# Splitting the selection bits between GpSimd and VectorE in a two-layer attention and FFN kernel

## The edit

Five masks select the value of a chunk in place of four. The masks of bit 0 and bit 1 stay on VectorE as bitwise operations; GpSimd makes the other three as comparisons of the index with 4, 8 and 12, and the last two predicated copies use the comparisons with 8 and 12. The masks of odd chunks have a buffer of their own, which lies over the landing place of the QKV weights of layer 1, so that load waits for the last select. The QKV weights of layer 0 are loaded and split in two pieces, query-key and value. The causal mask is added by four products of 64 rows in place of two of 128. The expert rows are ordered so that the last rows of each expert lie in 16 partitions of every remaining tile, the three products and their copy (CB) go, and three DMAs spread the weights. ScalarE has one exponential ahead of its first step. All orders of steps are new.

```diff
-BITS = 4
+BITS = 5
+BITS_BY = ("dve", "dve", "pool", "pool", "pool")
 PAIRS = LUT // 2
-SELECTS = ((0, 1, 1), (2, 3, 1), (4, 5, 1), (0, 2, 2), (6, 7, 1), (4, 6, 2), (0, 4, 3))
-SELECT_AFTER = (0, 0, 0, 2, 0, 5, 6)
+SELECTS = ((0, 1, 1), (2, 3, 1), (4, 5, 1), (0, 2, 2), (6, 7, 1), (0, 4, 3), (0, 6, 4))
+SELECT_AFTER = (0, 0, 0, 2, 0, 4, 6)
 
 
...
-PIECES = [("qkv0", "act", "dve"), ("wo0", "act", "dve"), ("qkv1", "act", "dve"),
+PIECES = [("qk0", "act", "dve"), ("v0", "act", "dve"), ("wo0", "act", "dve"), ("qkv1", "act", "dve"),
...
     "sp": """
-        LOAD:qkv0 LOAD:wo0 STK:0:0 STK:0:1 STK:0:2 STK:0:3 LOAD:qkv1 NM:0:0 NM:0:1 STK:1:0 STK:1:1 STK:1:2 STK:1:3
...
+        XL:0 LOAD:qk0 IDENT LUT IDX:0 IDX:1 MASKS XL:1 LOAD:v0 IDX:2 LOAD:wo0 STK:0:0 IDX:3 STK:0:1 STK:0:2 STK:0:3
+        NM:0:0 NM:0:1 STK:1:0 STK:1:1 STK:1:2 STK:1:3 LOAD:dn1_1 NM:1:0 LOAD:qkv1 NM:1:1 LOAD:dn1_2 LOAD:gu1_0
+        LOAD:dn1_0 LOAD:gu1_1 LOAD:gu1_2 ROPE LOAD:gu1_4 LOAD:gu1_6 LOAD:gu1_3 LOAD:dn1_5 LOAD:dn1_6 LOAD:dn1_4
...
     "dve": """
-        LNS:0 BIT:0:0 DIFF BIT:0:1 LNN:0 BIT:0:2 BIT:0:3 SELECT:0:0 X:0 LO:qkv0 BIT:1:0 SELECT:0:1 LNS:1 SELECT:0:2
-        SELECT:0:3 SELECT:0:4 QK:0 SELECT:0:5 SELECT:0:6 LNN:1 BIT:1:1 BIT:1:2 SELECT:1:0 SELECT:1:1 SELECT:1:2 X:1
...
+        LNS:0 LNN:0 DIFF BIT:0:0 LO:qk0 BIT:0:1 X:0 BIT:1:0 BIT:1:1 LNS:1 SELECT:0:0 SELECT:0:1 QK:0 SELECT:0:2
+        SELECT:0:3 SELECT:0:4 SELECT:0:5 LO:v0 SELECT:0:6 LNN:1 SELECT:1:0 SELECT:1:1 SELECT:1:2 BIT:2:0 X:1
+        SELECT:1:3 SELECT:1:4 MAX:0:0 MAX:0:1 MAX:0:2 SELECT:1:5 MAX:0:3 MAX:0:4 SELECT:1:6 MAX:0:5 MAX:0:6 BIT:2:1
+        BIT:3:0 SELECT:2:0 SELECT:2:1 MAX:0:7 QK:1 SELECT:2:2 SELECT:2:3 SELECT:2:4 SELECT:2:5 SELECT:2:6 BIT:3:1
...
     "pool": """
-        LNS:0 LNS:1 WLO:0 WLO:1 WLO:2 H:0:0 H:0:1 H:0:2 H:0:3 H:1:0 H:1:1 WLO:3 H:1:2 H:1:3 LO:gu1_0 H:0:4 H:0:5
...
+        LNS:0 BIT:0:2 BIT:0:3 LNS:1 BIT:0:4 BIT:1:2 BIT:1:3 WLO:0 BIT:1:4 BIT:2:2 BIT:2:3 WLO:1 BIT:2:4 WLO:2 H:0:0
+        BIT:3:2 H:0:1 BIT:3:3 H:0:2 H:0:3 H:1:0 BIT:3:4 H:1:1 WLO:3 H:1:2 H:1:3 LO:dn1_1 H:0:4 H:0:5 LO:dn1_0
+        LO:gu1_1 LNS:2 LO:gu1_0 H:1:4 LO:gu1_2 H:1:5 ROT:2 H:2:0 LNS:3 H:2:1 H:2:2 LO:gu1_3 LO:gu1_4 LO:gu1_5
...
-            return bit0b[:, 0:WIDTH[c]] if bit == 0 and c % 2 else bits[:, bit, 0:WIDTH[c]]
+            if c % 2:
+                return bitsQ[:, bit - 1, 0:WIDTH[c]] if bit else bit0b[:, 0:WIDTH[c]]
+            return bits[:, bit, 0:WIDTH[c]]
+
+        def bit_ready(eng, c, bit):
+            e = BITS_BY[bit]
+            eng.wait_ge(bits_done[e], BITS_NTH[e][c, bit] + 1)
+
+        def bits_free(eng, c):
+
+            if c >= 2:
+                eng.wait_ge(select_done, len(SELECTS) * (c - 1))
 
...
+                elif name == "qkv1":
+                    sp.wait_ge(select_done, len(SELECTS) * N_CHUNKS)
...
-                    sp.wait_ge(comb_rows_done, r - B + 1)
-                    sp.dma_start(comb_kept[r - B], comb_rows).then_inc(comb_in_dram, 16)
+                    unit_read(sp, ("CT", r, None))
+                    sp.dma_start(comb_kept[r - B], comb_rows[:, :]).then_inc(comb_in_dram, 16)
                 elif kind == "SPREAD":
 
-                    sp.wait_ge(comb_in_dram, 16 * (r - B + 1))
-                    sp.wait_ge(qk_lo, 1)
+                    if j == 0:
+                        sp.wait_ge(comb_in_dram, 16 * (r - B + 1))
+                        sp.wait_ge(qk_lo, 1)
+                    done = TS + NE // 2 * (j + 1) if j < 2 else NF[1]
                     if r > B:
-                        sp.wait_ge(weighted, TE * (r - B))
-                    sp.dma_start(combB[:, 0:NE, :], comb_kept[r - B].partition_broadcast(P)).then_inc(comb_spread, 16)
+                        sp.wait_ge(weighted, TE * (r - B - 1) + done - TS)
+                    if j < 2:
+                        part = slice(NE // 2 * j, NE // 2 * (j + 1))
+                        sp.dma_start(combB[:, part, :], comb_kept[r - B, part].partition_broadcast(P))\
+                            .then_inc(comb_spread[j], 16)
+                    else:
+                        sp.dma_start(combB[:, NE, :], comb_kept[r - B].unsqueeze(1).broadcast_to([NE, EPART, S]))\
+                            .then_inc(comb_spread[j], 16)
...
-                elif kind == "CB":
-
-                    banks_free(pe, s)
-                    if r == B:
-                        pe.wait_ge(esel_loaded, 16)
-                    unit_read(pe, ("CT", r, None))
-                    for x, t in enumerate(range(NE, TE)):
-                        mm = pe.matmul(banks(s)[:, x // 2, (x % 2) * S:(x % 2 + 1) * S], esel(t),
-                                       combT[0:40, :], start=True, stop=True)
...
-                    for r2 in range(2):
-                        diag = banks(("MAX", r, j))[:, r2, :].rearrange("p (a c) -> p a c", c=P)[:, 0:4:3, :]
-                        mm = pe.matmul(diag, identb[:, :], maskb[:, 0:1, :].broadcast_to([P, 2, P]), start=False,
-                                       stop=True, skip_group_check=True)
+                    for half in range(2):
+                        for r2 in range(2):
+                            rows = slice(HALF_P * r2, HALF_P * (r2 + 1))
+                            diag = banks(("MAX", r, j))[HALF_P * half:HALF_P * (half + 1), r2, :]\
+                                .rearrange("p (a c) -> p a c", c=P)[:, 0:4:3, HALF_P * half:]
+                            mm = pe.matmul(diag, eyeb[rows, :], maskb[rows, 0, 0:HALF_P * (2 - half)].unsqueeze(1)
+                                           .broadcast_to([HALF_P, 2, HALF_P * (2 - half)]), start=False, stop=True,
+                                           skip_group_check=True)
                     mm.then_inc(unit_ready, 1)
...
                 elif kind == "STM":
 
-                    for r2 in range(2):
-                        diag = banks(("ST", r, j))[:, r2, P:3 * P].rearrange("p (a c) -> p a c", c=P)
-                        mm = pe.matmul(diag, identb[:, :], maskb[:, 1:2, :].broadcast_to([P, 2, P]), start=False,
-                                       stop=True, skip_group_check=True)
+                    for half in range(2):
+                        for r2 in range(2):
+                            rows = slice(HALF_P * r2, HALF_P * (r2 + 1))
+                            diag = banks(("ST", r, j))[HALF_P * half:HALF_P * (half + 1), r2, P:3 * P]\
+                                .rearrange("p (a c) -> p a c", c=P)[:, :, 0:HALF_P * (half + 1)]
+                            mm = pe.matmul(diag, eyeb[rows, :], maskb[rows, 1, HALF_P * (1 - half):].unsqueeze(1)
+                                           .broadcast_to([HALF_P, 2, HALF_P * (half + 1)]), start=False, stop=True,
...
+            act.wait_ge(neg_half_set, 1)
+            act.activation(rsum[:, :], negh[:, :], ACT.Exp)
...
-                    act.copy(comb_rows, banks(s)[0:NE, 0, 0:S]).then_inc(comb_rows_done, 1)
-                    act.copy(combT[0:40, :], banks(s)[0:40, 0, 0:S]).then_inc(comb_hi, 1)
-                elif kind == "CB":
-                    unit_filled(act, s)
-                    wait(act, weighted, TE * (r - B))
-                    act.wait_ge(qk_lo, 1)
-                    act.copy(combB[:, NE:TE, :].rearrange("p a b -> p (a b)"),
-                             flat2(banks(s)[:, :, :])[:, 0:(TE - NE) * S]).then_inc(read_out(s), 1)
+                    act.copy(comb_rows[:, :], banks(s)[0:NE, 0, 0:S]).then_inc(read_out(s), 1)
                 elif kind == "NM":
...
                 elif kind == "BIT":
                     dve.wait_ge(idx_loaded[r], 16)
-                    if j == 0:
-                        wait(dve, value_done, PAIRS * (r - 1))
-                    else:
-                        wait(dve, select_done, len(SELECTS) * r)
+                    bits_free(dve, r)
                     dve.tensor_scalar(bit_of(r, j), idx_of(r), 1 << j, None, ALU.bitwise_and)\
-                        .then_inc(bits_done, 1)
+                        .then_inc(bits_done["dve"], 1)
                 elif kind == "SELECT":
 
...
+                if kind == "BIT":
+                    pool.wait_ge(idx_loaded[r], 16)
+                    bits_free(pool, r)
+                    pool.tensor_scalar(bit_of(r, j), idx_of(r), 4.0 * (j - 1), None, ALU.is_ge)\
+                        .then_inc(bits_done["pool"], 1)
...
-                    if j == TS:
-                        pool.wait_ge(comb_spread, 16 * (r - B + 1))
-                    elif j == TS + NE:
-                        unit_read(pool, ("CB", r, None))
-                    pool.tensor_tensor(hb[:, g % 2, :], hb[:, g % 2, :], combB[:, j - TS, :], ALU.mult).then_inc(weighted, 1)
+                    if (j - TS) % (NE // 2) == 0:
+                        pool.wait_ge(comb_spread[(j - TS) // (NE // 2)], 16 * (r - B + 1))
+                    pool.tensor_tensor(hb[:, g % 2, :], hb[:, g % 2, :], combB[:, min(j - TS, NE), :], ALU.mult).then_inc(weighted, 1)
...
 
```

(84 more changed lines are left out.)

136 lines of the change are left out of this document (44 added, 92 removed).

## What the kernel has to compute

```python
x = L0_attn_x                                   # (16, 256, 256)
xn = _layernorm(x)
x = x + L0_attn(xn) + L0_ffn(xn)                # both read the same xn
xn = _layernorm(x)
x = x + L1_attn(xn) + L1_ffn(xn)
# L0_attn, L1_attn: 16 heads of 16, causal softmax; L1 turns q and k by RoPE first
# L0_ffn: the weights are looked up in a table of 16 values
w = lut[idx]                                    # idx in 0..15; gate, up (688, 256), down (256, 688)
h = silu(xn @ lut[gate_idx].T) * (xn @ lut[up_idx].T); out = h @ lut[down_idx].T
# L1_ffn: 8 experts (176 wide), the top 2 by softmax(xn @ gate_w.T) weigh them, and one shared expert (352 wide)
comb = (one_hot(topk_i, 8) * topk_p[..., None]).sum(axis=1)
y = einsum("enc,ne->nc", expert_outputs, comb) + shared(xn)
```

## Where the time went without the edit

| what | value |
|---|---|
| time, median of 3 runs | 221.61 us (221.17 to 221.72) |
| profiled execution, its time | 221.16 us |
| profiled execution, span of the slowest core | 219.2 us |
| spans of the 8 cores | 216.0 to 219.2 us |
| TensorE busy | 191.8 us (87%) |
| VectorE busy | 159.5 us (73%) |
| ScalarE busy | 131.1 us (60%) |
| GpSimd busy | 95.2 us (43%) |

### Profiler output for the unedited kernel

The page is one execution under the profiler, slowest core; times in us unless marked ns, Lnnn a source line. Parts: engine busy times, 40 slices in busy tenths (PEclk is TensorE's granted clock), DMA queues, the critical chain, the costliest instruction groups (busy, mean ns, idle before and its releaser), DMA issues.

```text
span 219.2 us, 4589 instructions; the slowest of 8 cores (216.0 to 219.2 us)
## 1 busy us (share of the span) xinstructions
PE 191.8 (87%) x1706; PEld 164.8 (75%) x1706; DVE 159.5 (73%) x314; ACT 131.1 (60%) x224; POOL 95.2 (43%) x97
## 2 busy tenths in 40 slices
PE   0376399998999999989998999899999999999993
PEld 0366387685588977779997778778869988889993
DVE  2389998999999998367599654986387674544663
ACT  0699981988998857856637512537623635654040
POOL 5104014310441337363964995674981144343220
PEclk9999757999999999999999999999999999999999
DMA  4860456602653001999503576002653005000001
GB/s 107 245 217 0 67 95 104 171 4 38 106 88 62 4 0 13 252 263 320 168 21 54 91 240 142 7 3 43 103 95 56 3 2 194 2 0 3 28 20 48
DMA packets 10276, 19.05 MB, mean 87 GB/s; under 512 B 2560, under 2 KB 3984, under 8 KB 10000
## 3 DMA queue, kind: packets, MB, share of 16 engines
q1 hardware_dynamic: 10176, 18.68, 35.9%
q0 software_dynamic: 80, 0.10, 0.2%
HBM read 11.87 MB, written 0.54 MB: 57 GB/s over the span
## 4 chain that ended last, share of the span: by engine, by line
PE 51%; DVE 18%; issue 4%; ACT 2%; SPq 2%; DMA 1%; POOL 1%; DVEq 0%
PE gu L565 5%; PE gu L566 5%; PE gu L567 5%; PE acc L565 4%; DVE values L879 4%; PE pv L681 4%; PE acc L567 3%; PE acc L566 3%; DVE mx L984 3%; PE pairb L655 3%; PE paira L655 2%; PE paira L627 2%; SPq L502 2%; DVE mx L983 2%; PE pv L684 1%
## 5 line engine op out<-in xcount | busy, mean ns | idle before, releaser
L879 DVE COPY_PREDICATED values<-bits,values 128x1024 f32<-128x1024 uint16 (+1 forms) x28 | 38.0, 1387 | 1.5 <-ACT values L776 1.0
L565 PE MATMUL gu<-xT,wG 128*128 128x256 f32 x112 | 32.6, 291 | 0.1
L566 PE MATMUL gu<-xT,wG 128*128 128x256 f32 x112 | 31.6, 282 | 0.0
L567 PE MATMUL gu<-xT,wG 128*128 128x256 f32 x112 | 31.5, 281 | 0.0
L1059 POOL TENSOR_TENSOR hs<-hb,hs 128x256 fp32r<-128x256 f32 (+1 forms) x18 | 16.2, 903 | 30.4 <-ACT hs L855 30.3
L855 ACT CAST hs<-hb 128x256 fp32r<-128x256 f32 (+1 forms) x40 | 16.1, 406 | 19.5 <-POOL hb L1089 9.5
L1089 POOL TENSOR_TENSOR hb<-hb,combB 128x256 f32<-128x256 f32 x22 | 16.5, 754 | 23.2 <-DVE hb L1022 22.3
L1027 DVE TENSOR_TENSOR hs<-hb,hs 128x256 fp32r<-128x256 f32 x22 | 11.5, 528 | 18.2 <-ACT hs L855 18.2
L1015 DVE SCALAR_TENSOR_TENSOR th<-th,gu 128x256 f32<-128x256 f32 (+1 forms) x40 | 16.5, 413 | 10.4 <-ACT th L846 10.2
L776 ACT ACTIVATE values<-bits,lut,lutd 128x1024 f32<-128x1024 uint16 x16 | 18.7, 1231 | 7.1 <-DVE bits L871 5.4
L565 PEld LDWEIGHTS gu<-xT,wG 128*128 128x128 f32 x112 | 21.1, 188 | 1.2 <-DVE hb L1022 0.6
(11 more groups left out here) (192 smaller groups left out, 579.3 us busy)
## 6 DMA issues: line engine op xcount, KB each, us to landing
stk<-split SPq DMA_DIRECT2D x96, 64.0 KB, 2.4
rawG<-w_lin SPq DMA_DIRECT2D x7, 512.0 KB, 11.4
rawA<-w_lin SPq DMA_DIRECT2D x8, 256.0 KB, 5.1
combB<-comb_kept SPq DMA_DIRECT2D x2, 1024.0 KB, 6.6
rawQ<-w_lin SPq DMA_DIRECT2D x1, 776.0 KB, 4.5
idx<-idx SPq DMA_DIRECT2D x3, 256.0 KB, 7.0
rawB<-w_lin SPq DMA_DIRECT2D x1, 768.0 KB, 8.7
xt<-x_in SPq DMA_DIRECT2D x2, 256.0 KB, 5.0
```

Of the source, the lines that this page charges most:

```text
L565: pe.matmul(out, lhs(0), rhs(0), start=start, stop=False, **more)
L566: pe.matmul(out, lhs(0), rhs(1), start=False, stop=False, **more)
L567: return pe.matmul(out, lhs(1), rhs(0), start=False, stop=stop, **more)
L879: dve.copy_predicated(value_of(r, kept), bit_of(r, bit), value_of(r, other)).then_inc(select_done, 1)
```

## Expected

VectorE and TensorE together were taken to bind layer 0, TensorE alone from 160 us. Bits 3.3, head 1.7, expert broadcast some 1 and masks nothing sum to about 6 us saved: 215.6 us, range 211.5 to 220.0 us.

## Timing with the edit

The kernel now needs 7.8% more time.

The changed kernel takes 238.57 us (median of 6 runs, 237.71 to 246.56) against 221.12 us before: 1.0781 times as long, with a 95% interval of 1.0745 to 1.0817. It is 17.5 us slower where about 6 us less was forecast. The spans of the cores of the profiled execution, which took 237.93 us, differ far more than before: 224.8 to 236.2 us, against 216.0 to 219.2 us. This execution counts as slow, as the median core of one die is 1.4% longer than that of the other, but the spread is not particular to it: an execution of 238.48 us that counts as fast has cores from 224.0 us at a mean clock of 0.960 to 236.7 us at 0.906.

What follows compares the result with a forecast made beforehand.

Steps and rivals of the forecast that it cites:

- the masks counted as nothing: Causal masks, four 64-row products for two: a gain if the quadrants overlap, a cost if in turn; counted as nothing.
- eight masks off VectorE: Weight rebuilding in layer 0: VectorE makes eight bits instead of 16, freeing about 3.3 us on the engine that binds.
- the way to a slower kernel: GpSimd's comparisons, 2.79 us each, delay low weights and disturb selects, mask products run in turn: about 224 us; slower 0.08.
- The head: Start of layer 0: smaller first QKV piece removes a 1.4 us wait, table load moves earlier; 1.7 us gained.
- Layer 1: Expert broadcast in layer 1: without its three products per batch and copies, some 1 us gained over two batches.

## Looking back

### Why the prediction was wrong

**The main cause.** The kernel became 17.5 us slower, all of it in layer 0, and about half of that is TensorE running at half its clock in the middle of layer 0 on the cores that end last, which the four 64-row mask products bring about. In one execution of the changed kernel one core took 224.8 us at a mean clock of 0.954 and another 236.2 us at 0.905, with the same program. Layer 0 ends 19.0 us later than before on the second and 8.7 us later on the first, which leaves 10.3 us to the clock. From 60 to 80 us the second had TensorE busy all 20 us at a clock of 0.61, while VectorE fell to 12.22 us; before the change it was 19.65 and 19.36 us at full clock. Putting the 128-row mask products back, and nothing else, gave 229.90 us: 8.7 us returned, and in the profiled execution all cores lay between 222.7 and 226.3 us. Putting the 64-row products into the kernel before, and nothing else, cost 2.5 us (223.85 us): on two of eight cores the clock fell to half for some 13 us after a stretch in which TensorE was no less busy than before. The other half, the 8.7 us that a core with a good clock also loses, lies by its trace mostly in selects that GpSimd's comparisons hold up and in a first chunk of weights that is ready 3.3 us later; no run brought that half back.

**The step that failed first: the masks counted as nothing.** The prediction weighed only whether the four quadrant products overlap or run in turn, and put the term at zero. In time of their own they do cost nothing: on the chain that ended last four take 0.23 us at full clock (core 7 after), where two took 0.22 to 0.34 us (core 0 before).

```profile
85.39 0.33 PE paira L664 x2
...
85.72 0.22 PE pairb L664 x2
```
```profile
100.76 0.23 PE paira L682 x4
```

Their price is the clock, which the sum did not have at all, and it measured 8.7 us in the changed kernel and 2.5 us in the kernel before. The Trainium skill's "TensorE: Matmul & The Clock Gate" (section "What's actually happening") says that the array's clock has two states, 1.2 and 2.4 GHz, and that the engine's recent activity sets which; the trace agrees in the two levels, with products of 256 columns 0.21 us apart at half clock and 0.12 us at full.

**VectorE was not relieved.** The prediction took eight masks off VectorE at 0.41 us each, 3.3 us on an engine that binds. That price was right for the masks, but VectorE's busy time rose from 159.5 to 166.5 us, as some of its instructions took longer beside GpSimd: 4.07 us for a select of the last chunk that alone takes 1.56 us, 1.3 to 2.2 us for selects of earlier chunks that alone take 1.3 us. The prediction had named this as the way to a slower kernel, at about 224 us, and judged it unlikely because GpSimd had room; room on GpSimd was not the question. GpSimd's comparisons took 2.77 to 3.36 us each, twelve of them, against the 2.79 us that it feared. On a core at full clock the stretch from the third to the last chunk took 30.2 us with the comparisons on GpSimd, 26.5 us with them on VectorE and 24.7 us before. Letting GpSimd make twelve comparisons that nobody reads, on top of VectorE's, cost 8.8 us (244.60 against 235.78 us), while powers of a tiny tile that held it for 52.7 us cost nothing (233.45 us).

**The head lost what it was to gain.** The forecast was 1.7 us, by a smaller first piece of the QKV weights and an earlier table load. The wait for that piece's low half did go. But the query-key weights were loaded first and the table and the indices came later (table differences at 10.41 us, before 8.03 us), the first query-key product started at 15.05 us as against 14.92 (these products ended 1.3 us earlier, though, at 18.2 us), and the first chunk was ready 3.3 to 3.7 us later. TensorE's idle time before the second batch grew from 5.7 to 11.7 us, since VectorE still normalized that batch behind all selects of the first chunk. The late loads are not shown to be the cause: ordering the head as before, on top of the comparisons on VectorE and the 128-row masks, brought nothing back (234.95 against 234.66 us) and left the first chunk at 32.8 us in the mean of the cores. With the comparisons on GpSimd it is 34.4 us and before the change 31.1 us, so about half of its delay goes with the comparisons.

**Layer 1 went the way that was forecast, by more.** Without the selection products it takes 102.0 to 103.2 us from the last statistics to the end, against 105.2 us: 2.0 to 3.2 us less, where 1 us was counted. It is the only term that held in its direction, and no run separates it from the new orders of layer 1.

**What stays open.** The parts don't add up. With the comparisons on VectorE and the 128-row masks the kernel took 234.66 us in the median and 230.14 us at best, no less than with the masks alone (229.90 us): two selects then met GpSimd's subtraction of a low half and took 4.66 us, TensorE idled 3.2 us, its clock fell, and the second chunk came at 48.3 us where it came at 44.1 us. Filling TensorE's idle times with zero products raised the mean clock to 0.956 to 0.978 and the time only fell to 234.08 us; the falls in the loaded part of layer 0 became shorter but stayed, and the added products took time themselves. Which order of steps of VectorE and TensorE would stay clear of both was not tried, so the share of the new orders is not known. How the 64-row products bring the clock down isn't known either: the clock also fell in layer 0 in runs with 128-row masks and the comparisons on VectorE.

### What to carry to other kernels

Before moving work from VectorE to GpSimd, ask what VectorE runs beside it: here 0.41 us of VectorE became 2.8 to 3.4 us of GpSimd, and some of what VectorE streamed beside it took up to 2.6 us longer. When TensorE bounds a stage, read its granted clock stage by stage and core by core, and weigh a smaller product by what it does to the clock as well as by its own time. A mean clock over the span says little: here zero products, most of them in an idle head, took it from 0.905 on the slowest core to 0.956 or more on every core, and 4.5 us came back, while the 128-row masks, which kept the clock up in the loaded stage, gave 8.7 us.

### What was not expected of the hardware

- The granted clock fell to 0.50 although TensorE had been busy 6.99 of 8 us and had waited at most 0.8 us, once the masks were 64-row products; with 128-row products it stayed at 1.00 with 7.10 of 8 us. On another core of the same execution with 64-row products it stayed at 1.00 with the same 6.99 us.
- A comparison of 1024 two-byte values per partition took GpSimd 2.77 us at best and VectorE 0.41 us. The Trainium skill's "GPSIMD Engine Reference" (section "4.1 Engine selection") calls GpSimd roughly line-rate on operations with one input; by these rows it is 6.8 times slower than VectorE (2.77 / 0.41), and the measurement decides.
- VectorE's maxima, read from the matrix product's banks, kept 0.42 and 0.68 us beside GpSimd's instructions, while some selects, bits and subtractions beside them were stretched: a bit from 0.41 to 2.68 us, a subtraction of 1024 columns from 1.23 to 2.06 us.
